# The last two steps of a cross-attention kernel: heads 0 to 7 finished early, residual added by an identity matmul, another order on every engine

**Profiler page.** The page is one execution under the profiler, slowest core; times in us unless marked ns, Lnnn a source line. Parts: engine busy times, 40 slices in busy tenths (PEclk is TensorE's granted clock), DMA queues, the critical chain, the costliest instruction groups (busy, mean ns, idle before and its releaser), DMA issues.

```text
span 167.0 us, 3270 instructions
## 1 busy us (share of the span) xinstructions
PE 143.5 (86%) x1231; PEld 94.9 (57%) x1231; DVE 121.6 (73%) x187; ACT 91.1 (55%) x123; POOL 84.0 (50%) x128
## 2 busy tenths in 40 slices
PE   7898999996999999999999999999999687638711
PEld 7666656663666666666666666566656465423600
DVE  6157484868685898589858986899688987980693
ACT  3225573757466655955595649573958374642200
POOL 5000508050805084767486648744874587997030
PEclk9999999999999999999999999999999999996995
DMA  4797000500060006001400231012001000011003
GB/s 136 227 256 231 4 0 0 188 4 0 0 192 0 2 2 180 13 22 47 156 33 0 67 134 54 4 63 63 4 0 65 0 4 2 0 63 63 4 0 126
DMA packets 10816, 10.05 MB, mean 60 GB/s; under 512 B 681, under 2 KB 10801, under 8 KB 10801
## 3 DMA queue, kind: packets, MB, share of 16 engines
q1 hardware_dynamic: 10256, 9.58, 18.4%
q10 hardware_dynamic: 544, 0.26, 0.5%
HBM read 7.74 MB, written 2.10 MB: 59 GB/s over the span
## 4 chain that ended last, share of the span: by engine, by line
PE 70%; DVE 12%; ACT 7%; issue 5%; POOL 4%; DVEq 0%; ACTq 0%; POOLq 0%
PE m_ps L482 18%; PE m_ps L551 9%; PE m_ps L500 8%; PE s_ps L510 8%; PE m_ps L579 7%; PE s_ps L516 5%; PE m_ps L558 4%; ACT o_sb L755 3%; PE s_ps L585 3%; ACT prob L748 2%; PE m_ps L564 2%; PE m_ps L571 2%; DVE stats L885 2%; DVE y L880 2%; POOL z L431 2%
## 5 line engine op out<-in xcount | busy, mean ns | idle before, releaser
L831 DVE TENSOR_SCALAR_CACHE_REDUCE s_copy<-s_ps 128x3072 bf16<-128x3072 f32 x16 | 53.7, 3353 | 15.9 <-PE s_ps L510 15.9
L387 POOL TENSOR_SCALAR_AFFINE_SELECT prob<-prob 128x512 f32<-128x512 f32 (+1 forms) x47 | 35.5, 783 | 52.7 <-ACT prob L748 52.7
L748 ACT ACTIVATE prob<-s_ps,bias 128x2048 f32<-128x2048 f32 (+1 forms) x32 | 47.6, 1539 | 4.7 <-DVE bias L837 4.7
L510 PE MATMUL s_ps<-qz,kT_b 32*128 32x256 f32 (+1 forms) x192 | 31.6, 480 | 2.3 <-ACT prob L748 1.7
L842 DVE TENSOR_TENSOR all_nonzero<-s_copy,all_nonzero 128x3072 bf16<-128x3072 bf16 x16 | 28.0, 1747 | 0.0
L510 PEld LDWEIGHTS s_ps<-qz,kT_b 32*128 32x128 f32 x192 | 15.5, 183 | 13.3 <-ACT prob L748 7.6
L516 PE MATMUL s_ps<-qz,kT_b 32*128 32x256 f32 x128 | 22.5, 426 | 0.1
L551 PE MATMUL m_ps<-prob,v 128*32 128x256 f32 x240 | 19.2, 390 | 1.6 <-ACT attnT L760 1.6
L482 PE MATMUL m_ps<-xT_b,wq 128*128 128x256 f32 x64 | 16.8, 405 | 1.9 <-ACT o_sb L755 1.2
L755 ACT COPY o_sb<-m_ps 128x256 f32<-128x256 f32 x30 | 11.2, 373 | 9.7 <-PE m_ps L558 9.6
L500 PE MATMUL m_ps<-wv,cT_b 128*128 128x256 f32 x64 | 15.9, 392 | 0.4 <-ACT o_sb L755 0.2
(11 more groups left out here) (89 smaller groups left out, 175.5 us busy)
## 6 DMA issues: line engine op xcount, KB each, us to landing
xT_b<-in_xT_dram SPq DMA_DIRECT2D x8, 256.0 KB, 3.2
cT_b<-in_cT_dram SPq DMA_DIRECT2D x8, 256.0 KB, 3.7
x_b<-in_x_dram SPq DMA_DIRECT2D x8, 256.0 KB, 2.8
out_dram<-z SPq DMA_DIRECT2D x6, 256.0 KB, 2.1
wv<-in_WvT_dram SPq DMA_DIRECT2D x1, 256.0 KB, 3.0
wo<-in_WoT_dram SPq DMA_DIRECT2D x1, 256.0 KB, 4.9
out_dram<-y SPq DMA_DIRECT2D x1, 256.0 KB, 2.2
out_dram<-y SPq DMA_DIRECT2D x2, 128.0 KB, 2.1
```

Source lines behind the costliest of these rows:

```text
L387: pool.affine_select(out=diag, in_=diag, compare_op=ALU.is_ge, fill=0.0, base=0, pattern=[[0, n] for n in free] + [[1, P]], channel_multip ...
L510: return nc.tensor.matmul(s_ps[:, EARLY_BANK[strip], at:at + (heads.stop - heads.start) * S], kT_b[p][rows, j, 0:P], qz[p][rows, j, heads, ...
L748: nc.scalar.activation(prob[m % 2][:, part], s_ps[:, :, :].rearrange("p a n -> p (a n)")[:, part], ACT.Exp, bias=bias[m % 2][:, :], scale= ...
L831: nc.vector.tensor_scalar(s_copy[m % 2][:, :], s_ps[:, :, :].rearrange("p a n -> p (a n)"), SCALE, None, ALU.mult, ALU.max, accum_out=gmax ...
```

**Timings so far.**

| | us |
|---|---|
| median of 3 runs | 168.46 (167.66 to 168.74) |
| the profiled execution's own time | 168.49 |
| its span | 167.0 |

**Task.**

```python
qh = (q @ Wq.T).reshape(B, S, H, dh).transpose(0, 2, 1, 3)
kh = (k @ Wk.T).reshape(B, S, H, dh).transpose(0, 2, 1, 3)
vh = (v @ Wv.T).reshape(B, S, H, dh).transpose(0, 2, 1, 3)
scores = jnp.einsum('bhqd,bhkd->bhqk', qh, kh) / math.sqrt(dh)
scores = jnp.where(mask_pad == 0, NEG, scores)
scores = jnp.tril(scores)
scores = jnp.where(scores == 0, NEG, scores)
attw = jax.nn.softmax(scores, axis=-1)
out = jnp.einsum('bhqk,bhkd->bhqd', attw, vh)
out = out.transpose(0, 2, 1, 3).reshape(B, S, E)
out = out @ Wo.T + bo
return layer_norm(out + res, gamma, beta)      # (x - mu) * rsqrt(var + EPS) * gamma + beta
```

**Change tried.**

- Batch L - 1 (6): its attention transposes, division and projection move; each projection of the last batches is issued in parts (`y_part`), with the transpose of the score maximum between them. Its residual is added in PSUM by a matmul of the identity with `xbo` (`residual_part`), as is the last batch's. Statistics then read PSUM directly. Its first half is normalised on VectorE, its second on ScalarE and GpSimd, and each half has a store of its own.
- Batch L (7): rows, denominators, division and transposes of heads 0 to 7 are done while step 15 is at its scores and exp; heads 8 to 15 follow in the same way at the end (`last_rows`, `last_divide`, `last_columns`).
- The mask of nonzero scores is folded in pieces in the last two steps, and TensorE sums it after the last projection. The triangle of the second half of the `late` block moves from VectorE to GpSimd. The end's statistics, root and shift, gamma and beta are in another order; the three warming matmuls are gone.
- Banks of the last batch are reassigned accordingly, and a second `attnT` is added.

The diff, cut to its core:

```diff
--- before.py
+++ after.py
...

         last_O = [s_ps[:, 0, 0:S], s_ps[:, 1, 0:S]]
-        last_t = [s_ps[:, 2, :], s_ps[:, 3, :]]
-        last_aT = [s_ps[:, 4, 0:E], s_ps[:, 5, 0:E]]
-        last_y = [s_ps[:, 0, 0:E], s_ps[:, 1, 0:E]]
+        last_t = [Bk[:, :], s_ps[:, 2, :]]
+        last_aT = [Bk[:, 0:S], s_ps[:, 3, 0:S]]
+        last_y = [s_ps[:, 4, 0:E], s_ps[:, 5, 0:E]]
+        y6_ps = [A[:, 0:E], A[:, E:2 * E]]
         count_ps = Bk[0:1, :]
-        ok_ps = A[:, 0:P]
+        ok_ps = s_ps[:, 0, 0:P]


         gxT, gcT, gx = sb("gxT", [P, C, S]), sb("gcT", [P, C, S]), sb("gx", [P, T, E])
...
@@ -369,14 +371,17 @@
                 if has(b - 3):
                     store(b - 3)
             store(L - 2)
-            sp.wait_ge(s_beta6, T)
-            sp.dma_start(out[L - 1, :, :].rearrange("(t p) e -> p t e", p=P), y[(L - 1) % 2][:, :, :]).then_inc(s_out[(L - 1) % 2], 16)
-            for i in range(T):
-                sp.wait_ge(s_last_z, i + 1)
-                sp.dma_start(out[L, i * P:(i + 1) * P, :], y[L % 2][:, i, :]).then_inc(s_last_out, 16)
-            sp.wait_ge(s_out[0], 16 * (B // 2))
+            sp.wait_ge(s_beta6, 1)
+            sp.dma_start(out[L - 1, 0:P, :], y[(L - 1) % 2][:, 0, :]).then_inc(s_last_out, 16)
+            sp.wait_ge(s_last_z, 1)
+            sp.dma_start(out[L, 0:P, :], y[L % 2][:, 0, :]).then_inc(s_last_out, 16)
+            sp.wait_ge(s_last_z, 2)
+            sp.dma_start(out[L, P:S, :], y[L % 2][:, 1, :]).then_inc(s_last_out, 16)
+            sp.wait_ge(s_z6, 2)
+            sp.dma_start(out[L - 1, P:S, :], z[(L - 1) % 2][:, 1, :]).then_inc(s_last_out, 16)
+            sp.wait_ge(s_out[0], 16 * (B // 2 - 1))
             sp.wait_ge(s_out[1], 16 * (B // 2 - 1))
-            sp.wait_ge(s_last_out, 16 * T)
+            sp.wait_ge(s_last_out, 16 * 4)
             sp.wait_ge(s_flag, 1)
             with sp.If(sp.value_load(flag[0:1, 0:1], min_val=0, max_val=1)):
                 general_sync(sp)
...
@@ -393,6 +398,7 @@
                 cut_triangle(first, (GH,))
                 if m == M - 1:
                     cut_triangle(late[:, :, 0, :, :], (2, 2))
+                    cut_triangle(late[:, :, 1, :, :], (2, 2))
                 else:
                     cut_triangle(prob[m % 2][:, 1024:FIRST].rearrange("p (h s) -> p h s", h=2 * GH), (2 * GH,))
...
+            def root_and_shift(b):
+                p = b % 2
+                pool.wait_ge(s_var_dve, 2 * (b - L + 3))
+                pool.tensor_tensor(rstd[p][:, :], var_e[p][:, :], nhalf[:, :], ALU.pow).then_inc(s_rstd, 1)
+                pool.wait_ge(s_rstd, b + 1)
+                after(pool, s_z0, (b - 1) * T)
                 pool.tensor_tensor(shift[p][:, :], nmean[p][:, :], rstd[p][:, :], ALU.mult).then_inc(s_shift, 1)

             def times_gamma(b):
@@ -445,31 +459,33 @@
             pool.affine_select(out=upper[:, :], in_=upper[:, :], compare_op=ALU.is_ge, fill=0.0, base=0,
                                pattern=[[1, P]], channel_multiplier=-1).then_inc(s_upper, 1)

-            for m in range(M):
+            for m in range(M - 1):
                 b, j = m // 2, m % 2
                 if j == 0 and has(b - 1):
                     add_bias(b - 1)
-                if m == M - 1:
-                    add_bias(L)
                 if j == 0 and has(b - 3):
                     scale_and_shift(b - 3)
                 if j == 1 and has(b - 3):
                     times_gamma(b - 3)
                     plus_beta(b - 3)
-                if m == M - 1:
-                    scale_and_shift(L - 2)
                 triangles(m)
+            root_and_shift(L - 2)
+            times_gamma(L - 3)
+            plus_beta(L - 3)
+            add_bias(L)
+            triangles(M - 1)
+            root_and_shift(L - 1)
             times_gamma(L - 2)
             plus_beta(L - 2)
-            p = (L - 1) % 2
-            pool.wait_ge(s_agg, L * T)
-            pool.tensor_scalar(var_e[p][:, :], agg[p][:, :, 1], EPS, None, ALU.add).then_inc(s_var, 2)
-            pool.wait_ge(s_var, 2 * L)
-            pool.tensor_tensor(rstd[p][:, :], var_e[p][:, :], nhalf[:, :], ALU.pow).then_inc(s_rstd, 1)
+            pool.wait_ge(s_z0, (L - 1) * T + 1)
+            z6 = z[(L - 1) % 2][:, 1, :]
+            pool.tensor_tensor(z6, z6, gamma_b[:, :], ALU.mult).then_inc(s_z6, 1)
             for i in range(T):
                 pool.wait_ge(s_last_var, i + 1)
                 pool.tensor_tensor(rstd[L % 2][:, i:i + 1], var_e[L % 2][:, i:i + 1], nhalf[:, i:i + 1],
                                    ALU.pow).then_inc(s_last_rstd, 1)
+            pool.wait_ge(s_z6, 1)
+            pool.tensor_tensor(z6, z6, beta_b[:, :], ALU.add).then_inc(s_z6, 1)

             pool.wait_ge(s_flag, 1)
             with pool.If(pool.value_load(flag[0:1, 0:1], min_val=0, max_val=1)):
...
@@ -580,6 +596,24 @@
                                                 start=(c == 0), stop=(c == C - 1))
                     last.then_inc(s_y, 1)

+            def y_part(dst, columns, i, c, start):
+                return nc.tensor.matmul(dst, columns[:, c, i * P:(i + 1) * P], wo[:, c, :], start=start, stop=(c == C - 1))
+
+            def residual_part(dst, b, i):
+                pe.wait_ge(s_xbo, b * T + i + 1)
+                nc.tensor.matmul(dst, ident[:, :], xbo[b % 2][:, i, :], start=True, stop=False)
+
+            def last_rows(g, at, bank):
+                for i in range(T):
+                    last = nc.tensor.transpose(bank[:, i * S + at * P:i * S + (at + 1) * P],
+                                               o_sb[L % 2][:, g, i * P:(i + 1) * P], ident[:, :])
+                return last
+
+            def last_columns(c):
+                for i in range(T):
+                    last = nc.tensor.transpose(last_aT[c][:, i * P:(i + 1) * P], attn[:, i, c * P:(c + 1) * P], ident[:, :])
...
-                if b == L:
-                    pe.wait_ge(s_yx, L - 2 + j)
-                elif j == 0:
+                if j == 0:
                     pe.wait_ge(s_k, b + 1)
                 elif m == 1:
                     pe.wait_ge(s_k, 1)
@@ -657,16 +685,6 @@
                 pe.wait_ge(s_ob, m)
                 if m == 1:
                     project_v(1, A)
-                elif m == M - 2:
-                    pe.wait_ge(s_bias, m + 1)
-                    o_to_rows(L - 1, 0, Bk)
-                    out_project(L - 2, A)
-                    pe.wait_ge(s_attn, (L - 1) * T + 1)
-                    o_to_rows(L - 1, 1, Bk)
-                elif m == M - 1:
-                    out_project(L - 1, A)
-                    pe.wait_ge(s_exp, 2 * M - 1)
-                    keep_warm(last_t[0], 3)
                 else:
                     if j == 0:
                         project_q(b + 1, A)
@@ -677,35 +695,80 @@
                     if has(b - 1):
                         pe.wait_ge(s_bias, m + 1)
                         o_to_rows(b - 1, j, Bk)
+            m = M - 2
+            scores(m)
+            pe.wait_ge(s_yx, L - 2)
+            attn_to_columns(L - 2, A)
+            pe.wait_ge(s_v, L)
+            pe.wait_ge(s_tri, 3 * m)
+            pv_early(2 * m - 2, O_ps[0])
+            pv_late(2 * m - 2, O_ps[0])
+            pe.wait_ge(s_aTc, L - 1)
+            pv_early(2 * m - 1, O_ps[1])
+            pv_late(2 * m - 1, O_ps[1])
+            pe.wait_ge(s_ob, m)
+            y_part(A[:, 0:E], attnT, 0, 0, True)
+            spread_max(m)
+            y_part(A[:, 0:E], attnT, 0, 1, False).then_inc(s_y, 1)
+            y_part(A[:, E:2 * E], attnT, 1, 0, True)
+            y_part(A[:, E:2 * E], attnT, 1, 1, False).then_inc(s_y, 1)
+            pe.wait_ge(s_bias, m + 1)
+            o_to_rows(L - 1, 0, Bk)
+            pe.wait_ge(s_yx, L - 1)
+            o_to_rows(L - 1, 1, A)
+
+            m = M - 1
+            scores(m)
+            attn_to_columns(L - 1, A)
+            pe.wait_ge(s_v, B)
+            pe.wait_ge(s_tri, 3 * m)
+            pv_early(2 * m - 2, O_ps[0])
+            pv_late(2 * m - 2, O_ps[0])
+            pe.wait_ge(s_aTc, L)
+            pv_early(2 * m - 1, O_ps[1])
+            pv_late(2 * m - 1, O_ps[1])
+            pe.wait_ge(s_ob, m)
+            residual_part(y6_ps[0], L - 1, 0)
+            spread_max(m)
+            y_part(y6_ps[0], attnT, 0, 0, False)
+            y_part(y6_ps[0], attnT, 0, 1, False).then_inc(s_y, 1)
+            pe.wait_ge(s_bias, m + 1)
+            last_rows(0, 0, last_t[0])
+            last_rows(1, 1, last_t[0]).then_inc(s_last_tr, 1)
+            residual_part(y6_ps[1], L - 1, 1)
+            y_part(y6_ps[1], attnT, 1, 0, False)
+            y_part(y6_ps[1], attnT, 1, 1, False).then_inc(s_y, 1)
+            pe.wait_ge(s_last_attn, 1)
+            last_columns(0)
+
             pe.wait_ge(s_tri, 3 * M - 2)
             pv_early(N - 2, last_O[0])
+            pe.wait_ge(s_exp, 2 * M)
+            residual_part(last_y[0], L, 0)
             pe.wait_ge(s_tri, 3 * M - 1)
             pv_late(N - 2, last_O[0])
```

(257 more changed lines are left out.)

**After the run.**

| | before | changed |
|---|---|---|
| median, us | 168.38 (167.66 to 168.74) | 163.12 (162.04 to 164.12) |
| the profiled execution's own time | 168.49 | 162.65 |
| its span | 167.0 | 160.9 |

A forecast was written before the change was run, and what follows sets the result against it. In the last 30 us no engine is full and one dependency chain sets the end. Net 2.4 + 2.1 + 1.0 + 0.8 + 0.6 - 0.4 - 0.8 = 5.7 us; 168.5 - 5.7 = 162.8 us, range 161.0 to 165.2.

The forecast's parts named there:

- Triangles earlier: Step 15: GpSimd work goes ahead of exp, so triangles start near 146.1 instead of 148.49; 2.4 us gained.
- The mask's sum off the chain: Tail: TensorE's 2.11 us sum between the two last products goes behind the projection, hidden beside layer norm; 2.1 us gained.
- Exp 0.4 us later: Step 15: 0.4 us allowed because VectorE does the statistics (0.75 us) before its maximum; already inside the 2.4 us.
- Heads 0 to 7 early: Last batch: heads 0 to 7 being ready leaves half of the division, copies and transposes; about 1 us gained.
- residual in PSUM: Last batch: the residual add of 0.42 us ahead of each statistic disappears; 0.8 us gained.
- the third triangle: Tail, a cost: GpSimd cuts a third triangle of 0.64 us.
- the folding of the mask: Between last exp and last division, a cost: VectorE's folding pieces, about 1.5 us, of which part lands on the chain.
- one more store: Very end of the kernel, a cost: one more store issue of 0.37 us.
- GpSimd's root better hidden: Tail, last batch's layer norm: the GpSimd root is hidden better; 0.6 us gained.
- The slowest outcome that the prediction named: Tail: GpSimd's gamma, beta, bias meet VectorE's folding; triangles no earlier, longer queue and waits add 1 to 2 us; 170 us.

**Why the prediction was right.**

The forecast was 162.8 us, and the measured median is 163.12. The mechanism was right: the kernel's tail is one chain of dependences, and the time came from GpSimd's triangles starting when exp is ready and from TensorE's work for the mask leaving that chain. The main cause of the 5.3 us is the first: moving only GpSimd's triangles ahead of its gamma, beta, scale and shift made the kernel before 3.3 us faster (165.07 against 168.33 us), and with the mask's sum behind the projection as well it was 4.2 us faster (164.14). The remaining 1.0 us is the last batch's own chain. The split of the forecast between the terms, however, was off, and that the total came within 0.3 us is in part luck: the slower clock behind the wait and an exp that came sooner were not counted, while a gain of 0.6 us and losses of 1.2 us were counted of which little came.

1. **Triangles earlier, forecast 2.4 us.** From the start of exp to the first triangle it was 4.79 us (143.70 to 148.49) and is 2.04 (143.97 to 146.01): 2.75 us, what the forecast had before it took 0.4 off for a later exp. But the term was undersized, 3.3 us when done alone (interval 2.7 to 5.0), because the wait also lowered TensorE's clock (0.50 of full speed behind it, 1.00 with the wait filled), and the forecast left that out. TensorE had nothing to do from 146.66 to 149.19; from 150 to 153 the rows show 0.50 of full speed, with the engine fully busy, and with the triangles early they show 1.00. Filling the wait with eleven more warming matmuls gave 0.9 us (interval 0.5 to 1.6) with the triangles still late.

2. **The mask's sum off the chain, forecast 2.1 us.** This was oversized in the company of the first term. The 2.11 us were read from a stretch at 0.50 of full speed, where the six matmuls started 0.43 us apart. With the triangles early the first five ran in 1.24 us instead of 2.34. Moved alone, the sum gave 1.45 us (0.9 to 2.2), as the slow clock then met the transposes to rows, 1.86 us instead of 1.07; moved on top of the early triangles it gave 0.9 between the medians, with intervals of 2.7 to 5.0 and 3.0 to 5.3 us that overlap, and 1.0 us up to the last copy of a product in the traces. So the clock's share was counted under the sum, where it belongs to the wait: 2.4 + 2.1 = 4.5 was forecast for the two and 4.2 (3.0 to 5.3) was measured, right in the sum and wrong in the parts.

3. **Exp 0.4 us later, taken off the first term.** It didn't come. From the exp of step 14 to that of step 15 it was 9.37 us (134.33 to 143.70) and is 9.07 (134.90 to 143.97). VectorE does the statistics, 0.74 us, before the maximum, but the scores came sooner, at 137.31 instead of 137.43 although the trace was 0.57 us behind at exp 14, as projection and transposes lie closer together. That is a gain of 0.3 us where a loss of 0.4 was forecast, so this step was wrong by 0.7 us.

4. **Heads 0 to 7 early, forecast 1.0 us, and residual in PSUM, 0.8 us.** With the early half undone the changed kernel took 164.05 us, 0.9 more; with VectorE's addition put back 163.95, 0.8 more. The intervals of these times (3.5 to 5.1 us below before) overlap with the change's 4.5 to 6.0; in the traces, from the start of step 15's exp to the end of the last normalisation, it is 0.7 and 0.9 us more (13.78 and 13.90 against 13.04). So both terms came about as forecast. That together they are more than the 1.0 us left over above isn't settled by the times; in the traces that remainder is 2.2 us (15.22 against 13.04).

5. **What was given back, forecast 1.2 us for the third triangle, the folding of the mask and one more store.** Something was, but elsewhere. From the end of the last normalisation to the end of the span it is 3.9 us and was 3.8, so the store costs 0.1 us and not 0.4. The third triangle was cut by 148.28, and TensorE, on the chain, worked without a gap from 146.70 to 149.01 meanwhile. The folding piece ahead of the last division, 1.21 us, was done 0.45 us before that division could start. The chain of waits of the changed kernel at its end (start us, us, what):

```profile
151.19 1.04 DVE all_nonzero L929
152.23 0.39 DVE y L1070
152.63 0.37 DVE stats L1076
...
153.31 0.47 DVE y L1084
153.78 0.68 DVE y L1098
154.46 0.35 DVE stats L1076
...
155.29 0.76 POOL rstd L485
...
156.14 0.87 DVE y L1091
```

The last folding piece, 1.04 us, lies on this chain but costs nothing that shows: the first statistics start 0.74 us after the projection's last six matmuls begin (151.82), and it is the same 0.74 in the kernel with the early half undone, where VectorE stood waiting for TensorE. What costs is VectorE and GpSimd working side by side behind it. From the first statistics (152.56) to the end of the last normalisation (157.01) it is 4.45 us, against 4.86 us from the first addition before (158.37 to 163.23). Two additions of 0.42 us went and 0.41 us were won, so about 0.4 us came back there. In the timeline one beta of VectorE takes 0.48 us (at 155.13), with only GpSimd's root of 128x1 beside it, but the last one, at 156.14, takes 0.87 beside GpSimd's beta of batch 6, which started at 156.01; in the same way batch 6's beta on VectorE takes 0.76 us at 153.70, beside GpSimd's gamma. The last normalisation's extra 0.39 us lies on the chain outright. That reading is from the traces; no run moved GpSimd's beta away.

6. **GpSimd's root better hidden, forecast 0.6 us.** This step failed: the root was hidden before and isn't now. Before, it ran beside VectorE's gamma and the beta pair of batch 6, and the chain of waits didn't pass through it:

```profile
161.34 0.72 POOL L471 TENSOR_TENSOR rstd<-var_e,nhalf 128x1 f32<-128x1 f32 x1 [0.87 <-DVE var_e L967]
```

In the changed kernel the chain above passes through it, 0.76 us at 155.29. What was won there is that batch 6's beta pair no longer stands in the way: from the last variance to the end of the last normalisation it is 1.80 us and was 1.98, 0.2 less and not 0.6.

The slowest outcome that the prediction named, GpSimd's pairs colliding with VectorE's folding so that the triangles gain nothing, happened only in part: the bias pair of batch 7 met the folding piece at 143.85 and took 2.14 us where it takes 1.4 in other steps, and still ended 0.06 us before exp's first part. Of that reserve almost nothing is left. In the same way GpSimd's beta pair took 2.92 us beside the fold of 1.74 us before, and 1.40 us in the changed kernel, at 142.39, where no fold ran beside it. What it is in the two engines that makes such pairs slow isn't shown.

**What to carry to other kernels.**

TensorE's wait on the chain had two prices here, its own 2.5 us and the granted clock of 0.50 from 150 to 153, at which TensorE did what came after it (1.00 and 0.9 us less with the wait filled); so read the granted clock of the stretch before taking a duration from it as the worth of moving that work. When an engine off the critical path has housekeeping queued in front of the one instruction that everybody waits for, put that instruction first: here this one reordering gave 3.3 of 5.3 us. Terms that share a cause, here the wait and the work slowed by it, can't be added from runs or rows in which both are present.

**What the runs showed that was not expected.**

- TensorE's clock fell only after the idle time was over: 1.00 in the two idle us (147 to 149), 0.50 from 150 to 153 under full load, and 1.00 again from 154 to 163.
- In some executions the clock also dips in the middle of the kernel, where the program is the same in all. The kernel before with only the triangles moved had this row in its profiled execution (from:to in us, length, TensorE busy, instructions, granted clock as a share of full speed, DMA share, GB/s), and its exp of step 6 came 52.34 us after the exp of step 0 instead of 50.97:

```profile
42.00:45.00 3.00, 3.00 (x22) 0.51 0.00 0
```

  Three of the eight traces have such a dip (0.51, 0.67 and 0.66 of full speed from 42 to 45), and in them exp of step 4 comes 1.4 to 1.6 us later after that of step 0. Times of one kernel differ by 1 to 2 us, about as much as single terms of the forecast, which is why intervals here are wide; that the dips make up that spread is likely but not shown.
- In all three traces of the changed program VectorE's addition near 59 us, in a part that the change leaves alone, came 0.69 us after the previous work instead of 0.26, and all later steps stood 0.4 us later. It is part of the gap between the 6.5 us of the tail and the 6.1 us of the span. Its cause was not tried.
